# Output projection two pairs behind, and one division for both heads' outputs

**Trace summary.** The page is one execution under the profiler, slowest core; times in us unless marked ns, Lnnn a source line. Parts: engine busy times, 40 slices in busy tenths (PEclk is TensorE's granted clock), DMA queues, the critical chain, the costliest instruction groups (busy, mean ns, idle before and its releaser), DMA issues.

```text
span 1174.0 us, 38474 instructions
## 1 busy us (share of the span) xinstructions
PE 1079.8 (92%) x15187; PEld 754.6 (64%) x15187; DVE 853.8 (73%) x2082; ACT 723.6 (62%) x1342; POOL 620.5 (53%) x632
## 2 busy tenths in 40 slices
PE   5799999989999998999999999998999998999985
PEld 3566667666676666666666666665666666676654
DVE  5677787777777776787777778777777876777763
ACT  3566666665666665666666666665575655666652
POOL 4454554645555555555555555455465555555553
PEclk9699999999999999999999999999999999999996
DMA  4043422435233243422335333253433334233332
GB/s 126 17 65 49 84 56 56 85 50 78 52 77 64 57 79 49 85 56 57 84 49 85 53 79 61 53 85 52 77 61 80 57 56 78 51 76 56 62 69 44
DMA packets 273586, 76.52 MB, mean 65 GB/s; under 512 B 246784, under 2 KB 273024, under 8 KB 273408
## 3 DMA queue, kind: packets, MB, share of 16 engines
q1 hardware_dynamic: 273408, 74.06, 34.5%
HBM read 11.08 MB, written 4.19 MB: 13 GB/s over the span
## 4 chain that ended last, share of the span: by engine, by line
issue 36%; POOL 24%; PE 21%; DMA 11%; SPq 4%; ACT 2%; DVE 1%; POOLq 0%; ACTq 0%
POOL w_lo L382 12%; DMA oT_lo<-o_lo 11%; POOL o_lo L388 8%; SPq L311 3%; POOL hid_lo L393 3%; PE b_s L578 2%; ACT o_hi L804 2%; PE b_y L474 1%; PE b_q L474 1%; PE b_s L551 1%; PE b_k L476 1%; PE b_k L475 1%; PE b_q L476 1%; PE b_k L474 1%; PE b_q L475 1%
## 5 line engine op out<-in xcount | busy, mean ns | idle before, releaser
L388 POOL TENSOR_TENSOR o_lo<-o,o_hi 128x512 f16<-128x512 f32 x128 | 149.1, 1165 | 419.1 <-ACT o_hi L804 419.1
L382 POOL TENSOR_TENSOR w_lo<-weights,w_hi 128x512 f16<-128x512 f32 x256 | 292.5, 1164 | 1.2 <-ACT w_hi L791 1.2
L970 DVE SCALAR_TENSOR_TENSOR weights<-b_s,causal 128x512 f32<-128x512 f32 x256 | 177.0, 692 | 114.9 <-PE b_s L551 114.8
L760 ACT ACTIVATE q_sq<-b_q 128x512 f32<-128x512 f32 x128 | 76.6, 599 | 249.9 <-PE b_q L476 249.9
L791 ACT ACTIVATE w_hi<-weights 128x512 f16<-128x512 f32 x256 | 160.4, 627 | 53.7 <-DVE weights L970 53.7
L375 POOL TENSOR_TENSOR norm_inv<-norm_sq,minus_half 128x2 f32<-128x2 f32 x128 | 89.6, 700 | 77.4 <-DVE norm_sq L992 77.4
L578 PE MATMUL b_s<-v_hi,w_hi 128*128 128x66 f16 x1024 | 121.2, 195 | 2.4
L578 PE MATMUL b_s<-v_lo,w_hi 128*128 128x66 f16 x1024 | 120.4, 194 | 0.0
L578 PEld LDWEIGHTS b_s<-v_hi,w_hi 128*128 128x128 f16 x1024 | 95.4, 98 | 38.8 <-POOL w_lo L382 15.0
L578 PE MATMUL b_s<-v_hi,w_lo 128*128 128x66 f16 x1024 | 119.5, 194 | 0.0
L997 DVE SCALAR_TENSOR_TENSOR q_lo<-b_q,norm_inv,q_hi 128x512 f16<-128x512 f32 x128 | 96.1, 751 | 31.2 <-ACT q_hi L772 31.2
(11 more groups left out here) (193 smaller groups left out, 3118.0 us busy)
## 6 DMA issues: line engine op xcount, KB each, us to landing
x_in<-X SPq DMA_DIRECT2D x16, 256.0 KB, 4.5
x_res<-X SPq DMA_DIRECT2D x16, 256.0 KB, 3.6
out<-out_sb SPq DMA_DIRECT2D x16, 256.0 KB, 2.8
k_tok<-k_hi SPq DMA_TRANSPOSE x128, 2.4
k_tok<-k_lo SPq DMA_TRANSPOSE x128, 2.4
oT_hi<-o_hi SPq DMA_TRANSPOSE x128, 2.4
oT_lo<-o_lo SPq DMA_TRANSPOSE x128, 2.5
wv<-WvT SPq DMA_DIRECT2D x1, 512.0 KB, 3.8
```

Source lines behind the costliest of these rows:

```text
L382: pool.tensor_tensor(w_lo[:, h], weights[:, h], w_hi[:, h], ALU.subtract).then_inc(w_lo_ready[h], 1)
L388: pool.tensor_tensor(o_lo[:, :, :, :], o[:, :, :, :], o_hi[:, :, :, :], ALU.subtract)\
L970: dve.scalar_tensor_tensor(out=weights[:, h], in0=b_s[h][:, :].rearrange("p (c q) -> p c q", c=C), scalar=W_SCALE, in1=causal_all, op0=ALU ...
```

**Starting point.**

- measured time: 1166.36 us
- the profiled execution's own time: 1175.7 us
- its span: 1174.0 us
- TensorE matmul (PE) busy: 1079.8 us, 92%
- VectorE (DVE) busy: 853.8 us, 73%
- ScalarE (ACT) busy: 723.6 us, 62%
- GpSimd (POOL) busy: 620.5 us, 53%
- mean granted TensorE clock: 0.98

**Reference program.**

```python
def _fastmax_causal_p1(q, k, v):
    qn = jnp.max(jnp.linalg.norm(q, axis=-1), axis=-1)[..., None, None]
    kn = jnp.max(jnp.linalg.norm(k, axis=-1), axis=-1)[..., None, None]
    q = LIM * q / qn
    k = LIM * k / kn
    n = q.shape[2]
    kv = jnp.cumsum(k[..., :, None] * v[..., None, :], axis=2)
    num = A0 * jnp.cumsum(v, axis=2) + A1 * jnp.einsum('bhnd,bhnde->bhne', q, kv)
    ksum = jnp.cumsum(k, axis=2)
    den = A0 * jnp.arange(1, n + 1, dtype=q.dtype) + A1 * jnp.einsum('bhnd,bhnd->bhn', q, ksum)
    return num / den[..., None]
...
x = L0_attn_X
xn = _layernorm(x, axis=-1)
s = _L0_attn_ref(xn, L0_attn_Wq, L0_attn_Wk, L0_attn_Wv, L0_attn_Wo, L0_attn_bo)   # heads, then vh @ Wo.T + bo
g = _silu(_L0_ffn_ref(xn, L0_ffn_w_gate, L0_ffn_w_up, L0_ffn_w_down))
x = x + s * g
```

**Change tried.** The output projection in unit u takes pair u-2 in place of u-1, so `o_hi`, `o_lo`, `oT_hi` and `oT_lo` get two buffers each and the DMA semaphores two counters each. The two score banks become one tensor of two banks, and `normalise` makes one reciprocal and one multiply over both heads, after the own-chunk products of both. What hangs on the end of a batch's projection moves by one pair: `mix` and `add_residual` and the transpose of `mixed` from t = 1 to t = 2, the store from t = 2 to t = 3; the sums of `xn` for the next batch move from t = 2 to t = 1.

```diff
             def turn_outputs(u):
-                if some(u):
-                    sp.wait_ge(y_part, u)
+                if some(u - 1):
+                    sp.wait_ge(y_part, u - 1)
                 sp.wait_ge(o_hi_ready, u + 1)
-                sp.dma_start(oT_hi[:, :, :], o_hi[:, :, :, :].rearrange("p c h e -> p (c h e)"), transpose=True)\
-                    .then_inc(oT_hi_in, 16)
+                sp.dma_start(oT_hi[:, u % 2], o_hi[:, u % 2].rearrange("p c h e -> p (c h e)"), transpose=True)\
+                    .then_inc(oT_hi_in[u % 2], 16)
...
-                if some(2 * u):
-                    pe.wait_ge(o_ready, 2 * u)
+                if some(u):
+                    pe.wait_ge(o_ready, u)
...
-            def project_out(u, mixed_before):
+            def project_out(u):
                 t = u % NP
-                pe.wait_ge(oT_hi_in, 16 * (u + 1))
-                pe.wait_ge(oT_lo_in, 16 * (u + 1))
+                mixed_before = u // NP
+                pe.wait_ge(oT_hi_in[u % 2], 16 * (u // 2 + 1))
+                pe.wait_ge(oT_lo_in[u % 2], 16 * (u // 2 + 1))
...
                     attend_before(u)
-                    if t == 1 and not first:
+                    if t == 1 and not last:
+                        sum_xn(b + 1)
+                    if t == 2 and not first:
                         turn_mixed(b - 1)
-                    if t == 2 and not last:
-                        sum_xn(b + 1)
...
                     attend_own(u, 0, half, pair)
...
-                    if not (first and t == 0):
-                        project_out(u - 1, b)
+                    if not (first and t < 2):
+                        project_out(u - 2)
                     attend_own(u, 1, half, pair)
 
             batches(body)
-            project_out(NB * NP - 1, NB - 1)
+            project_out(NB * NP - 2)
+            project_out(NB * NP - 1)
             turn_mixed(NB - 1)
...
-            def normalise(u, h):
-                dve.wait_ge(o_ps, 2 * u + h + 1)
-                if h == 0 and some(u):
+            o_banks = b_s_both[:, :, 0:C * VE].rearrange("p h (c e) -> p h c e", c=C)
+
+            def normalise(u):
+                dve.wait_ge(o_ps, 2 * u + 2)
+                if some(u):
                     dve.wait_ge(o_lo_ready, u)
-                dve.reciprocal(rden[:, h], o_bank(h)[:, :, DH:DH + 1]).then_inc(rden_ready, 1)
-                dve.wait_ge(rden_ready, 2 * u + h + 1)
-                dve.tensor_tensor(o[:, :, h], o_bank(h)[:, :, 0:DH], rden[:, h].to_broadcast([P, C, DH]), ALU.mult)\
-                    .then_inc(o_ready, 1)
+                dve.reciprocal(rden[:, :, :, :], o_banks[:, :, :, DH:DH + 1]).then_inc(rden_ready, 1)
+                dve.wait_ge(rden_ready, u + 1)
+                dve.tensor_tensor(o[:, :, :, :].rearrange("p c h e -> p h c e"), o_banks[:, :, :, 0:DH],
+                                  rden[:, :, :, :].to_broadcast([P, 2, C, DH]), ALU.mult).then_inc(o_ready, 1)
...
-                    if t == 1 and not first:
+                    if t == 2 and not first:
                         mix(b - 1)
```

More of the change, by code:

```diff
@@ L152, in build @@
         o = sb("o", [P, C, 2, DH])
[L153 to L158, removed]
+        o_hi = sb("o_hi", [P, 2, C, 2, DH], F16)
+        o_lo = sb("o_lo", [P, 2, C, 2, DH], F16)
+        oT_hi = sb("oT_hi", [P, 2, C, P], F16)
+        oT_lo = sb("oT_lo", [P, 2, C, P], F16)
+        b_s_both = ctx.enter_context(nc.psum_tensor("b_s", [P, 2, 512], F32))
         b_q = pb("b_q")
@@ L166, in o_bank @@
         def o_bank(h):
-            return b_s[h][:, 0:C * VE].rearrange("p (c e) -> p c e", c=C)
+            return b_s_both[:, h, 0:C * VE].rearrange("p (c e) -> p c e", c=C)
         norms_ps_view = b_n[:, 0:N // 2]
@@ L257, in build @@
         o_lo_ready = sem("o_lo_ready")
-        oT_hi_in = sem("oT_hi_in")
-        oT_lo_in = sem("oT_lo_in")
+        oT_hi_in = [sem("oT_hi_in0"), sem("oT_hi_in1")]
+        oT_lo_in = [sem("oT_lo_in0"), sem("oT_lo_in1")]
         y_part = sem("y_part")
@@ L307, in turn_outputs @@
             def turn_outputs(u):
-                if some(u):
-                    sp.wait_ge(y_part, u)
+                if some(u - 1):
+                    sp.wait_ge(y_part, u - 1)
                 sp.wait_ge(o_hi_ready, u + 1)
-                sp.dma_start(oT_hi[:, :, :], o_hi[:, :, :, :].rearrange("p c h e -> p (c h e)"), transpose=True)\
-                    .then_inc(oT_hi_in, 16)
+                sp.dma_start(oT_hi[:, u % 2], o_hi[:, u % 2].rearrange("p c h e -> p (c h e)"), transpose=True)\
+                    .then_inc(oT_hi_in[u % 2], 16)
                 sp.wait_ge(o_lo_ready, u + 1)
-                sp.dma_start(oT_lo[:, :, :], o_lo[:, :, :, :].rearrange("p c h e -> p (c h e)"), transpose=True)\
-                    .then_inc(oT_lo_in, 16)
+                sp.dma_start(oT_lo[:, u % 2], o_lo[:, u % 2].rearrange("p c h e -> p (c h e)"), transpose=True)\
+                    .then_inc(oT_lo_in[u % 2], 16)
             load_x(0)
@@ L335, in body @@
                         turn_outputs(u - 1)
-                    if t == 2:
+                    if t == 3:
                         if not first:
@@ L385, in outputs_lo @@
                 pool.wait_ge(o_hi_ready, u + 1)
-                if some(u):
-                    pool.wait_ge(oT_lo_in, 16 * u)
-                pool.tensor_tensor(o_lo[:, :, :, :], o[:, :, :, :], o_hi[:, :, :, :], ALU.subtract)\
+                if some(u - 1):
+                    pool.wait_ge(oT_lo_in[u % 2], 16 * (u // 2))
+                pool.tensor_tensor(o_lo[:, u % 2], o[:, :, :, :], o_hi[:, u % 2], ALU.subtract)\
                     .then_inc(o_lo_ready, 1)
@@ L550, in scores @@
                             rows = slice(h * DH, (h + 1) * DH)
-                            mm = pe.matmul(b_s[h][:, cols], k_part[rows, cols], q_part[rows, u % 2, cols],
+                            mm = pe.matmul(b_s_both[:, h, cols], k_part[rows, cols], q_part[rows, u % 2, cols],
                                            start=(p == 0), stop=(p == 2), skip_group_check=True)
@@ L580, in attend_own @@
                 mm.then_inc(o_ps, 1)
-            def project_out(u, mixed_before):
+            def project_out(u):
                 t = u % NP
-                pe.wait_ge(oT_hi_in, 16 * (u + 1))
-                pe.wait_ge(oT_lo_in, 16 * (u + 1))
+                mixed_before = u // NP
+                pe.wait_ge(oT_hi_in[u % 2], 16 * (u // 2 + 1))
+                pe.wait_ge(oT_lo_in[u % 2], 16 * (u // 2 + 1))
                 if t == 0 and some(mixed_before):
                     pe.wait_ge(mixed_ready, mixed_before)
-                split_product(b_y[:, :], [w[:, t, :] for w in wo_p], (oT_hi[:, :, :], oT_lo[:, :, :]),
+                split_product(b_y[:, :], [w[:, t, :] for w in wo_p], (oT_hi[:, u % 2], oT_lo[:, u % 2]),
                               start=(t == 0), stop=(t == NP - 1)).then_inc(y_part, 1)
@@ L644, in _ @@
                 pe.wait_ge(diag_ready, i + 1)
-                pe.matmul(b_s[i][:, :], ones_r[:, :], down_diag[:, 4 * i:4 * i + 4, :], start=True, stop=True)\
+                pe.matmul(b_s_both[:, i], ones_r[:, :], down_diag[:, 4 * i:4 * i + 4, :], start=True, stop=True)\
                     .then_inc(down_ps, 1)
@@ L705, in body @@
                         spread_norms(n)
-                    if t == 2 and not first:
+                    if t == 2 and not last:
+                        pe.wait_ge(xc_lo_ready, b + 2)
+                    if t == 3 and not first:
                         pe.wait_ge(out_ready, b)
-                    if t == 3 and not last:
-                        pe.wait_ge(xc_lo_ready, b + 2)
                     if t == 4 and not last:
@@ L742, in body @@
                         scale_of_columns()
-                    if first and t == 1:
+                    if first and t == 2:
                         pe.wait_ge(wo_hi_ready, 1)
                         pe.wait_ge(wo_lo_ready, 1)
-                    if not (first and t == 0):
-                        project_out(u - 1, b)
+                    if not (first and t < 2):
+                        project_out(u - 2)
                     attend_own(u, 1, half, pair)
             batches(body)
-            project_out(NB * NP - 1, NB - 1)
+            project_out(NB * NP - 2)
+            project_out(NB * NP - 1)
             turn_mixed(NB - 1)
@@ L799, in copy_outputs @@
             def copy_outputs(u):
[L800 to L804, removed]
+                act.wait_ge(o_ready, u + 1)
+                if some(u - 1):
+                    act.wait_ge(oT_hi_in[u % 2], 16 * (u // 2))
+                    act.wait_ge(o_lo_ready, u - 1)
+                act.activation(o_hi[:, u % 2], o[:, :, :, :], ACT.Copy).then_inc(o_hi_ready, 1)
             def copy_xnT(b, bank):
@@ L969, in make_weights @@
                     dve.wait_ge(w_lo_ready[h], u)
```

(31 more changed lines are left out.)

**Estimate beforehand.** The prediction took TensorE, 92% busy, to bound the kernel, with GpSimd's `w_lo` close behind. Its terms summed as 1166.4 - 29 + 3 + 4 = 1144 us, with a range of 1132 to 1162.

**Outcome.** Faster: a run takes 2.7% less time than it did.

The kernel after takes 1133.98 us (median of 4 runs, 1132.64 to 1137.39) against 1166.33 us before, a ratio of 0.9731 (95% interval 0.9701 to 0.9761): 32.4 us less. The predicted 1144 us is 10 us too slow; the time lies inside the range, near its lower end.

A forecast was written before the change was run, and what follows sets the result against it.

The forecast's parts named there:

- the 29.0 us of TensorE's waits for `oT_lo`: Output projections on TensorE: 34.3 us of waits for transpose `oT_lo`, less 5.3 us for the last, were to go.
- the next wait: After the transpose, projections would wait for GpSimd's `w_lo` of head 1: 3 us more allowed, on 15.0 us.
- 4 us for a later `o`: Merged division on VectorE starts after head 1, `o` 0.27 us later; two units per batch, 9 us at most, 4 taken.
- the strongest rival named beforehand: Later `o` holds up scores in every unit, 35 us against 29 won, giving 1172 us; chance of slower 0.11.
- the two allowances: Amounts added back to the forecast time: 3 us for waits for `w_lo` and 4 us for the later `o`.

**Why the prediction was right in direction and too small in size.**

**The main cause.** The gain is that the output projection no longer stands behind a transpose that has only just been issued. With the projection put back to the pair before (and `mix`, which hangs on it), and everything else of the change kept, the kernel took 1169.31 us against 1170.85 us for the kernel before (ratio 0.9986, 0.9966 to 1.0007) and 29.1 us of waits for `oT_lo` were back; with the lag and the old division, one head at a time, it took 1133.99 us, the whole change 1133.98 us.

**Right: which wait goes, and its size.** The forecast was that the 29.0 us of TensorE's waits for `oT_lo`, all but the last projection's, go away. The trace has 34.3 us of them before and 4.9 us after, all of it the last: 29.4 us. The transposes themselves are as slow as before (45 of 128 over 3 us before, 48 after); they are hidden, not faster. A delay put in on purpose shows the slack: one more transpose ahead of each `oT_lo` raised the kernel before from 1170.85 to 1347.73 us, and the kernel after only from 1133.98 to 1150.43 us. There no projection but the last waited for `oT_lo`; TensorE waited 14.3 us for the transposes of k, which the extra one pushed back in the queue.

**Right in mechanism, with little weight: the next wait.** The forecast gave back 3 us to waits for GpSimd's `w_lo`. They rose from 15.0 to 19.7 us, 4.7 us, but TensorE's idle time outside the projection's waits rose by 1.9 us in all. It is no new bound: a batch without slow transposes takes 67.3 us in the kernel after, as before.

**Wrong: 4 us for a later `o`.** The forecast was that one division over both heads, begun after head 1, delays VectorE by 0.27 us and shows in two units of each batch. The operation is as sized (691 ns over two heads against 425 ns for one), but it costs nothing that can be seen: 1133.98 us with it and 1133.99 us without. These two were measured in different sets, in which the kernel before itself differed by 4.5 us, so the times alone would not exclude 4 us; but from the start of batch 1 to that of batch 15 the traces show 943.37 us with it and 943.40 us without. The scores that need the bank stand behind the projections of q and k on TensorE, and waited for `o` once in the whole run, 1.1 us, against once and 0.8 us before. It also gains nothing. VectorE's busy time fell by 32.4 us, the same number as the time; that is chance, since with the old division VectorE was 31.2 us busier and the time was the same. For the same reason the strongest rival named beforehand, that a later `o` holds up the scores in each unit and ends at 1172 us (1175 with the 3 us for `w_lo`, which that sum left out), didn't come about.

**Wrong: a wait was priced by its idle time alone.** Without the two allowances the sum would have been 1166.4 - 29 = 1137.4 us, 3.4 us above the measured 1134.0. That much lies inside the interval of this comparison. But the lag with the old division, measured beside a kernel before of 1170.85 us, was 36.9 us faster (35 to 40 by its interval), clearly more than 29. In the profiled pair PE's busy time for the same 15187 matmuls fell too, by 8.5 us. Part of that can be read from single rows of the kernel before. Matmuls overlap, and a wait is counted from the end of the last one before it, so the overlap is lost besides: in the chain the first matmul after a wait takes 0.38 us where those behind it take 0.22 and 0.21. That is 0.16 us in each of 37 waits, an estimate of 6 us. With the lag undone and the rest kept, 32 such waits came back, the clock stayed at 1.00 between start-up and the last batch, and PE was busy 1077.7 us, 6.4 more than in the kernel after. And in the kernel before, after one wait of 1.67 us, the clock was down. The timeline of TensorE:

```profile
295.96 0.20 PE L578 MATMUL b_s<-v_hi,w_lo 128*128 128x66 f16 x1
297.83 0.58 PE L474 MATMUL b_y<-oT_hi,wo_hi 128*128 128x512 f16 x1 [1.67 <-DMA oT_lo<-o_lo]
298.21 0.63 PE L475 MATMUL b_y<-oT_lo,wo_hi 128*128 128x512 f16 x1
298.64 0.63 PE L476 MATMUL b_y<-oT_hi,wo_lo 128*128 128x512 f16 x1
```

and its window from there:

```profile
297.80:301.10 3.30, 3.27 (x18) 0.50 0.15 30
```

The granted clock is 0.50, the lower of the two levels (1.2 of 2.4 GHz), for some 3.3 us, and matmuls start 0.43 us apart in place of 0.21. The Trainium skill, TensorE: Matmul & The Clock Gate, "Part 1: The HAM clock gate", has matmuls of 512 columns start 426.7 ns apart while the array is cold and 215.7 ns once warm; this trace agrees. From the issue of the transpose that this wait was for to the issue of the next one it took 11.27 us, the longest such time outside the first batch. The length of a wait doesn't settle whether the clock falls: after a longer one in the same kernel it stayed at full speed.

```profile
821.88 0.38 PE L474 MATMUL b_y<-oT_hi,wo_hi 128*128 128x512 f16 x1 [1.94 <-DMA oT_lo<-o_lo]
...
821.80:825.30 3.50, 3.41 (x45) 1.00 0.15 30
```

The Trainium skill's opening page, Trainium Kernel Development and Optimization, "Performance Expectations", calls matmul busy time a bad metric for how close a kernel is to roofline (the most that the hardware could do), because matmuls are pipelined. This case agrees in so far as the busy time differs by 8.5 us between two kernels with the same matmuls.

**Left open.** Why about a third of the transposes take 3 to 5 us where the others take 2.5, in runs of neighbours, no run here shows. How many were slow in the timed runs isn't known either, so the 38.4 us between the profiled executions can't be brought down to the 32.4 us of the timed ones term by term.

**What to carry to other kernels.**

Look at the spread of a DMA's landing, not its median: here the median of 2.5 us fitted the schedule, and the third of them that took over 3 us cost some 30 us, because the consumer stood in order ahead of the work that leads to the next transfer. If a whole unit of slack can be had for a second buffer, such a consumer belongs one unit later. A shorter operation on an engine whose result nobody waits for is worth nothing; before counting its busy time as a gain, look in the list of waits for who waits for it.

**What the runs showed of the hardware.**

- An idle gap of TensorE can cost more than its length. After one of 1.67 us the clock was granted at 0.50 for some 3.3 us, though after one of 1.94 us in the same kernel it stayed at 1.00. With an extra transpose ahead of each `oT_lo`, one pair behind, and 101 waits of 146.2 us in all, the kernel's mean clock was 0.946, and one unit of that kernel, read row by row, paid 1.6 us for the clock beside its wait.
- One more transpose in each unit made the others land late more often: with it 70 of 128 transposes of `o_lo` took over 3 us, without it 48 of 128 (both two pairs behind), and the median from issue to landing rose from 2.5 to 3.2 us. That comes on top of the 1.27 us by which its own issue puts off the next one.
- A VectorE multiply over two PSUM banks, 128x512, takes 691 ns, as much as one over 128x512 of a single bank (692 ns for the weights), and the reciprocal 208 ns for 8 columns in two banks against 178 ns for 4 in one.
